# A vision layer's attention and experts on one core: SyncE sends a new tile table ahead of query loads, and waits for the sums' landing one pair of heads later

## The chip, the cores and the metric

The kernel runs on one core of one Trainium2 chip. The metric is device time in microseconds for one execution, as the median of several runs on the same chip. Engines are named as in the profile: PE is TensorE, ACT is ScalarE, DVE is VectorE, POOL is GpSimd, SP is SyncE, which here issues nearly all DMAs.

## The reference, cut to what matters

```python
def reference(x, ...):                       # x: [4, 64, 56, 56]
    h = tok_ref(x, ...)                      # gated 3x3 convolution -> [4, 3136, 64]
    h = layernorm(h + attn_ref(h, ...))      # 8 heads of 8, every token attends to 3136 keys
    h = layernorm(h + ffn_ref(h, ...))       # 16 experts, the best 2 of each token, own layernorm inside
    return h

def attn_ref(x, ...):
    scores = einsum('bihd,bjhd->bhij', q, k) / sqrt(8) + col_bias
    out = einsum('bhij,bjhd->bihd', softmax(scores, -1), v)
    return out @ Wo + bo

def ffn_ref(x, ...):
    topk_vals, topk_idx = top_k(x @ gate_w + gate_b, 2)
    expert_out = einsum('bsef,efh->bseh', relu(einsum('bsh,ehf->bsef', x, w1) + b1), w2) + b2
    y = x + sum(softmax(topk_vals)[..., None] * take(expert_out, topk_idx), 2)
    return layernorm(y) * gamma + beta
```

## The kernel before, in words

A first stage computes the convolution, the queries, keys and values. The attention stage (`fused_phase`) then runs over 28 chunks of 448 queries, seven for each of the four images. A chunk has four passes, one for each pair of heads. In a pass TensorE multiplies 24 tiles of 128 keys with the chunk's queries for both heads (L1395), ScalarE takes the exponential of each result from PSUM into `probs` (L1543), and TensorE multiplies that with the values into `p_mixed` (L1413), with a sum of the exponentials as one more row. A pass is 12 rounds of two key tiles. VectorE copies `p_mixed` out at the end of a pass (L1584).

Into this stream the kernel puts the rest of the layer as side work, a piece in a given round of a given pass. In the chunk after a chunk's attention, VectorE divides by the sums (from round 7 of the first pass, L1598), TensorE projects, VectorE normalises, and the routing picks two experts for each token. GpSimd then scatters the tokens to a buffer in HBM, `sorted_tokens`, sorted by expert (L1255). After four chunks, a group, VectorE computes a table of 44 tiles of 128 sorted tokens: for each its row in the buffer and its expert (round 7 of the last pass of chunks 4, 8, ... 24, L1755). In the next four chunks the tiles go through their experts' two layers, 11 tiles in a chunk: in rounds given by `STEP_AT` TensorE transposes a tile's tokens (L1456) and multiplies with the two weight matrices (L1460, L1464). The first step of a chunk lies in round 3 of the first pass, the next ones in rounds 6, 8 and 10. TensorE executes its matmuls in program order, so a transpose that waits for its tile holds the scores behind it.

All DMAs of this part but the gathers and scatters are issued by SyncE, one after the other, from a program written out in this order for each pass: store the outputs of finished tiles and load the tiles four further on (`tiles`), store finished blocks (`store_out`), load the next chunk's queries of this pair once the scores are done with the old ones (`load_queries`, or `load_keys` as well at the turn to a new image), store the mixed rows of the pass before (`store_mixed`, whose place in HBM is used for every chunk). At the end of a chunk come the last `store_mixed`, then after every fourth chunk the new table (`take_table`) with the loads of tiles 0 and 1, then `load_sums`, which reads the mixed rows back as numerators and denominators in four DMAs, then the loads of tiles 2 and 3. `take_table` sends the table to one partition (`trow`), waits for its landing and for the scatters; `load_tile` reads a row and an expert from there into a register (L1311, L1313) and issues the two DMAs (L1312 tokens, L1314 weights). `load_sums` ends with a wait for its own four DMAs, since the next chunk's first store would overwrite what they read.

The stage ends at L1212 with a barrier of all engines. A last stage then runs what is left of the experts, with its own program.

Of the kernel before, what the change touches and what calls it, by code (L numbers as in the profile page):

```python
# [44 lines left out]
PAIRS = H // 2  # L45
# [5 lines left out]
GROUP = 4  # L51
# [946 lines left out]
def runs(stage, n):  # L998

    return not isinstance(n, int) or stage[0] <= n <= stage[1]  # L1000
# [25 lines left out]
def side_count(n, p, r):  # L1026

    own = sum(side_events(n, a, b) for a in range(PAIRS) for b in range(ROUNDS) if (a, b) < (p, r))
    return done(ROUTE, n, 4) + done(EXPERTS, n, 3 * PER_CHUNK) + own
# [30 lines left out]
def fused_phase(k):  # L1060
# [15 lines left out]
    with ExitStack() as ctx:  # L1076
        def sem(name):
            return ctx.enter_context(nc.semaphore(name))
# [82 lines left out]
        num_in = sem("numerators_in")  # L1161
# [50 lines left out]
        with nc.Block() as block:  # L1212
# [64 lines left out]
            @block.sync  # L1277
            def _(sp):
                def load_keys(b, p):
                    at = b * H + 2 * p  # L1280
                    cut = N - TAIL
                    sp.dma_start(kst[p][0:HROWS, 0:N], k.d_k[at]).then_inc(k_in[p], 16)
                    sp.dma_start(kst[p][HROWS:P, 0:cut], k.d_k[at + 1, :, 0:cut]).then_inc(k_in[p], 16)
                    sp.dma_start(kst[p][HROWS:P, N:NP], k.d_k[at + 1, :, cut:N]).then_inc(k_in[p], 16)

                def keys_there(b, p):
                    sp.wait_ge(k_in[p], 48 * (b + 1))
                    sp.wait_ge(v_in[p], b + 1)

                def load_queries(n, p):  # L1290
                    at = n // NCH * H + 2 * p
                    c = n % NCH
                    sp.dma_start(qst[p][:], k.d_q[at:at + 2, :, c * CH:c * CH + CH].rearrange(
                        "h r n -> (h r) n")).then_inc(q_in[p], 16)

                def store_mixed(n, p):
                    sp.wait_ge(mx_out, n * PAIRS + p + 2)
                    sp.dma_start(k.d_mx[p], mixed[p][:]).then_inc(mx_stored[p], 16)

                def load_sums(n):  # L1300
                    for p in range(PAIRS):
                        sp.wait_ge(mx_stored[p], n * 16 + 17)
                    sp.wait_ge(o_rdy, n + 1)
                    rows = k.d_mx.rearrange("p (h g r) n -> (p h) g r n", h=2, g=2)
                    for g in range(2):
                        sp.dma_start(num[:, g, :], rows[:, g, 0:HD, :]).then_inc(num_in, 16)
                        sp.dma_start(den[:, g, :], rows[:, g, HD:HD + 1, :].to_broadcast([H, HD, CH])).then_inc(num_in, 16)
                    sp.wait_ge(num_in, n * 64 + 64)

                def load_tile(i):  # L1310
                    row = sp.value_load(trow[0:1, 2 * i:2 * i + 1], min_val=0, max_val=3 * REGION_ROWS - P)  # L1311
                    sp.dma_start(xs[i % 4][:], k.d_x[bass.ds(row, P), :]).then_inc(tile_in[i % 4], 16)  # L1312
                    e = sp.value_load(trow[0:1, 2 * i + 1:2 * i + 2], min_val=0, max_val=EXP - 1)  # L1313
                    sp.dma_start(wt[i % 4][:], k.d_w[bass.ds(e, 1)].rearrange("o p c -> (o p) c")).then_inc(tile_in[i % 4], 16)  # L1314

                def store_tile(i):
                    row = sp.value_load(trow[0:1, 2 * i:2 * i + 1], min_val=0, max_val=3 * REGION_ROWS - P)
                    sp.dma_start(k.d_x[bass.ds(row, P), :], ys[i % 4][:]).then_inc(y_stored[i % 4], 16)

                def tiles(n, p):  # L1320

                    for r in range(ROUNDS):
                        if (p, r) in STEP_AT and STEP_AT[p, r] >= 2:
                            i = (n - EXPERTS[0]) % GROUP * PER_CHUNK + STEP_AT[p, r] - 2
                            sp.wait_ge(side_out, side_count(n, p, r + 1))
                            store_tile(i)
                            if i + 4 < TILES:
                                load_tile(i + 4)

                def take_table(n):  # L1330

                    sp.wait_ge(tab_rdy, n // GROUP)
                    sp.dma_start(trow[:], table[:]).then_inc(tab_in, 16)
                    sp.wait_ge(tab_in, 16 * (n // GROUP))
                    sp.wait_ge(scattered, 128 * n)

                def store_out(n):
                    m = n - FINISH[0]
                    b, c = m // NCH, m % NCH
                    sp.wait_ge(out_rdy, m + 1)  # L1340
                    sp.dma_start(k.out[b, c * CH:c * CH + CH, :].rearrange("(t p) c -> p t c", p=TM),
                                 z[(n - 1) % 4][:]).then_inc(out_done[(n - 1) % 4], 16)

                for p in range(PAIRS):
                    sp.sem_inc(mx_stored[p], 1)
                for p in range(PAIRS):
                    load_keys(0, p)
                    load_queries(0, p)
                for n in range(ITERS):
                    new_keys = n and n % NCH == 0  # L1350
                    turn = n + 1 < ITERS and (n + 1) % NCH == 0
                    for p in range(PAIRS):
                        if p == 0 and new_keys:
                            keys_there(n // NCH, PAIRS - 1)
                            load_queries(n, PAIRS - 1)
                        if runs(EXPERTS, n):
                            tiles(n, p)
                        if p == 2 and runs(FINISH, n):
                            store_out(n)
                        if n + 1 < ITERS:  # L1360
                            sp.wait_ge(s_rdy, n * PER_IT + (p + 1) * UNITS)
                            if turn:
                                load_keys((n + 1) // NCH, p)
                                if p:
                                    keys_there((n + 1) // NCH, p - 1)
                                    load_queries(n + 1, p - 1)
                            else:
                                load_queries(n + 1, p)
                        if p + 1 < PAIRS:
                            store_mixed(n, p)  # L1370
                    store_mixed(n, PAIRS - 1)
                    if n % GROUP == 0 and n:
                        take_table(n)
                        load_tile(0)
                        load_tile(1)
                    load_sums(n)
                    if n % GROUP == 0 and n:
                        load_tile(2)
                        load_tile(3)

            @block.tensor
            def _(pe):
# [69 lines left out]
                def turn(pl, t):  # L1452
                    s, _, times = pl.tile(t)
                    pe.wait_ge(tile_in[s], times * 32 + 32)
                    pe.sem_inc(carrier_pe, 1)
                    nc.tensor.transpose(p_side[0:C, P:2 * P], xs[s][:], k.ident[:]).then_inc(side_in, 1)  # L1456
# [97 lines left out]
            def _(dve):  # L1554
# [211 lines left out]
                def take_second(pl, t):  # L1766
                    s, _, times = pl.tile(t)
                    if not isinstance(times, int) or times:
                        dve.wait_ge(y_stored[s], times * 16)
                        dve.sem_inc(carrier_dve, 1)  # L1770
                    v.tensor_tensor(ys[s][:], p_side[:, 2 * P:2 * P + C], wt[s][:, C + FF:2 * C + FF],
                                    ALU.add).then_inc(side_out, 1)
# [160 lines left out]
        def table_of(tile):  # L1933
            i = sum(tile >= stop for _, stop in LISTS)
            return trows[i], tile - (LISTS[i][0] if i else 0)
# [427 lines left out]
```

## Time and profile before

| | us |
|---|---|
| median of 3 runs | 2805.29 (2804.53 to 2807.23) |
| the profiled execution | 2805.56 |
| its span, first to last instruction | 2803.7 |
| PE busy | 2572.0 (92%) |
| ACT busy | 2456.7 (88%) |
| DVE busy | 1100.6 (39%) |
| POOL busy | 616.0 (22%) |

The mean granted clock of TensorE over the span is 0.952 of its full speed. The span is what the profiler sees between the first and the last instruction; the rest of the execution's time lies around it. Busy shares are averages over stages: the attention stage, from about 332 to 2627 us, is most of it. In the timelines each row has its start, its length, engine, line of the kernel, operation and tiles, how many instructions were merged into it, and in brackets the time that the engine stood idle before it and what ended that.

### The profile page before, as it was taken

To read this page: it belongs to the slowest core of one execution; us is meant where nothing else is said; L and a number is where in the kernel's file an instruction comes from. 1 tells how busy PE (TensorE), PEld (TensorE's weight loads), DVE (VectorE), ACT (ScalarE), POOL (GpSimd) and SP (SyncE) were. 2 spreads that over 40 slices of the span, in tenths; PEclk is the share of its full clock that TensorE was granted. 3 is DMA by queue.
4 is the path that set the end of the run, shared out by engine and by line. 5 is a ranking of instruction groups with operands and counts; after the bars stand their busy time and mean duration, and the time that the engine had idled before them with its cause. 6 is when DMAs were issued, how large, how long until landed. Compare 5 with 4: busy or idle time off the path is not lost. (4 is left out here: it accounts for less than half of the span.)

```text
span 2803.7 us, 63612 instructions
## 1 busy us (share of the span) xinstructions
PE 2572.0 (92%) x20845; PEld 808.9 (29%) x20845; DVE 1100.6 (39%) x3686; ACT 2456.7 (88%) x3272; POOL 616.0 (22%) x672
## 2 busy tenths in 40 slices
PE   7799699999999999999999999999999999999773
PEld 3344222222222222222222222222222222222352
DVE  7686302222222333333333333334333334333387
ACT  5566499999999999999999999999989999999521
POOL 5344001001111102222211222221222221122254
PEclk9899799999999999999999999999999999999755
DMA  5977600000123111222132222221232221222253
GB/s 129 266 203 179 170 25 22 27 26 30 42 59 96 52 51 54 65 57 63 52 85 70 55 60 61 56 57 53 75 83 59 60 63 43 61 55 64 73 126 73
DMA packets 263193, 210.27 MB, mean 75 GB/s; under 512 B 136296, under 2 KB 259048, under 8 KB 262344
## 3 DMA queue, kind: packets, MB, share of 16 engines
q1 hardware_dynamic: 237256, 184.16, 23.6%
q0 software_dynamic: 15136, 12.91, 2.5%
q10 hardware_dynamic: 10464, 9.01, 1.2%
q8 instruction: 175, 2.87, 0.4%
q14 instruction: 162, 1.33, 0.2%
HBM read 113.82 MB, written 100.71 MB: 77 GB/s over the span
## 5 line engine op out<-in xcount | busy, mean ns | idle before, releaser
L1543 ACT ACTIVATE probs<-p_scores 128x896 f32<-128x896 f32 x2688 | 2216.5, 1007 | 70.8 <-PE p_scores L1395 62.7
L1413 PE MATMUL p_mixed<-probs,stage_v 128*9 128x448 f32 x10752 | 1272.0, 545 | 13.4 <-DVE mixed L1584 10.9
L1395 PE MATMUL p_scores<-stage_q,stage_k 64*128 64x448 bf16 x5376 | 813.0, 358 | 48.7 <-ACT probs L1543 15.2
L1395 PEld LDWEIGHTS p_scores<-stage_q,stage_k 64*128 64x128 bf16 x5376 | 202.8, 93 | 1071.9 <-ACT probs L1543 970.9
L1255 POOL DMA_INDIRECT sorted_tokens<-x_token_major,sorted_rows x216 | 204.9, 949 | 1019.3 <-DVE sorted_rows L1722 961.8
L1761 DVE COPY tile_turned<-p_side 64x128 f32<-64x128 f32 x253 | 71.5, 283 | 669.7 <-PE p_side L1464 443.9
L1413 PEld LDWEIGHTS p_mixed<-probs,stage_v 128*9 128x9 f32 x10752 | 160.3, 88 | 349.2 <-issue 175.7
L1584 DVE COPY mixed<-p_mixed 128x448 f32<-128x448 f32 x112 | 69.6, 621 | 294.9 <-PE p_mixed L1413 294.3
L1244 POOL TENSOR_TENSOR block_out<-block_out,gamma 112x256 f32<-112x256 f32 x19 | 13.7, 722 | 652.0 <-DVE block_out L1651 652.0
L1236 POOL DMA_INDIRECT expert_rows<-sorted_tokens,sorted_rows x152 | 142.9, 940 | 59.6 <-issue 45.4
L540 PE MATMUL p_h<-gated_taps,tok_w 128*64 128x448 f32 x280 | 118.4, 559 | 7.0 <-DVE gated_taps L834 7.0
L687 ACT ACTIVATE gate_tanh<-p_s,tok_b_half 128x448 f32<-128x448 f32 x140 | 83.8, 633 | 45.9 <-DVE gated_taps L834 33.6
L518 PE MATMUL p_h<-padded_and_a_row_on,tok_w 128*64 128x448 f32 x224 | 103.6, 573 | 17.8 <-DVE padded_and_a_column_on L724 12.9
L2110 ACT ACTIVATE tile_turned<-p_scores 64x128 f32<-64x128 f32 x69 | 18.6, 271 | 108.1 <-PE p_scores L2039 58.9
L532 PE MATMUL p_s<-hidden,tok_w 64*128 64x448 f32 x280 | 83.1, 593 | 21.3 <-ACT hidden L673 19.8
L1460 PE MATMUL p_side<-tile_turned,tile_weights 65*128 65x128 f32 x506 | 100.3, 279 | 0.0
L1456 PE MATMUL p_side<-ident,tile_tokens 128*64 128x128 f32 x253 | 75.2, 297 | 27.0 <-DMA tile_weights<-expert_weights 13.5
L1600 DVE RECIPROCAL recips<-denominator_sums 64x112 f32<-64x112 f32 x108 | 90.7, 840 | 2.1
L1764 DVE TENSOR_SCALAR tile_hidden<-p_side 128x128 f32<-128x128 f32 x253 | 69.3, 274 | 46.7 <-PE p_side L1464 45.5
L1961 POOL DMA_INDIRECT expert_rows<-sorted_tokens,sorted_rows x72 | 69.7, 969 | 77.7 <-DMA sorted_tokens<-tile_outputs 42.7
L1464 PE MATMUL p_side<-tile_weights,tile_hidden 128*128 128x64 f32 x506 | 86.8, 253 | 0.0
L834 DVE SCALAR_TENSOR_TENSOR gated_taps<-gate_tanh,padded_and_a_row_on 128x448 f32<-128x448 f32 x112 | 76.5, 706 | 21.8 <-ACT gate_tanh L687 21.6
(269 smaller groups left out, 2168.2 us busy)
## 6 DMA issues: line engine op xcount, KB each, us to landing
tile_weights<-expert_weights SPq DMA_DIRECT2D x257, 128.0 KB
sorted_tokens<-zeros SPq DMA_DIRECT2D x28, 920.0 KB
mixed_rows<-mixed SPq DMA_DIRECT2D x112, 224.0 KB, 2.3
stage_q<-q_rows SPq DMA_DIRECT2D x112, 112.0 KB, 2.2
tile_tokens<-sorted_tokens SPq DMA_DIRECT2D x322, 32.0 KB
sorted_tokens<-tile_outputs SPq DMA_DIRECT2D x322, 32.0 KB
tile_weights<-expert_weights ACTq DMA_DIRECT2D x65, 128.0 KB
stage_k<-k_rows SPq DMA_DIRECT2D x16, 392.0 KB, 4.7
```

The costliest lines, as they stand in the source:

```text
L518: m = mm(p_h1[0:C, 0:CH], k.w1[:, s, :], window(slot_buf(b, s), c, TAPS_LO[s]), start=(s == 0), stop=(s == NSLOT - 1))
L532: mm(p_s[(NSLOT * it + s) % BANKS][:, 0:CH], k.w2[half, s, :], h1[half, :], start=True, stop=True).then_inc(s_sum, 1)
L540: m = mm(p_h[C:P, 0:CH], k.w3[:, s, :], ts[:, s, :], start=(s == 0), stop=(s == NSLOT - 1))
L687: a(th[:, i % 2, :], p_s[i % BANKS][:, 0:CH], ACT.Tanh, bias=k.b2[:, s:s + 1], scale=0.5).then_inc(th_rdy, 1)
L1236: nc.gpsimd.indirect_dma_start(yg[m % 2][:, a, t, :], None, k.d_x, bass.IndirectOffsetOnAxis(ap=pos[:, m, a, t:t + 1], axis=0)).then_inc(g ...
L1255: nc.gpsimd.indirect_dma_start(k.d_x, bass.IndirectOffsetOnAxis(ap=pos[:, j, a, t:t + 1], axis=0), k.x_tm[:, j * 4 + t, :], None).then_inc ...
L1395: m = mm(p_sc[u % AHEAD][:, h, 0:CH], kst[p][at, u * P:u * P + P], qst[p][at, :], start=True, stop=True)
L1413: m = mm(p_mx[o32:o32 + HD + 1, 0:CH], vst[p][:, h, t, :], probs[:, t % RING, h, :], start=(r == 0), stop=(r == ROUNDS - 1))
L1460: mm(p_side[:, 0:P], wt[s][0:C + 1, C:C + FF], xT[half_][:], start=True, stop=True).then_inc(side_in, 1)
L1464: mm(p_side[:, 2 * P:2 * P + C], hT[half_][:], wt[s][:, 0:C], start=True, stop=True).then_inc(side_in, 1)
L1543: a(probs[:, u % RING], p_sc[u % AHEAD][:, :, 0:CH], ACT.Exp).then_inc(e_rdy, 1)
L1600: normal(v.reciprocal(rec[:, at], dsum[:, at]))
```

## The change

`take_table` is cut in two. The send goes to the last pass of a chunk that ends a group, behind that pass's tile stores and loads and ahead of its query or key loads; the waits for its landing and for the scatters stay where the whole was. The wait for the four DMAs of the sums leaves `load_sums` and comes back in the next chunk, ahead of the first `store_mixed`. Nothing else changes; line numbers behind L1307 move by one to six.

```diff
                     for g in range(2):
                         sp.dma_start(num[:, g, :], rows[:, g, 0:HD, :]).then_inc(num_in, 16)
                         sp.dma_start(den[:, g, :], rows[:, g, HD:HD + 1, :].to_broadcast([H, HD, CH])).then_inc(num_in, 16)
-                    sp.wait_ge(num_in, n * 64 + 64)
...
-                def take_table(n):
+                def send_table(n):
 
                     sp.wait_ge(tab_rdy, n // GROUP)
                     sp.dma_start(trow[:], table[:]).then_inc(tab_in, 16)
+
+                def table_there(n):
+
                     sp.wait_ge(tab_in, 16 * (n // GROUP))
                     sp.wait_ge(scattered, 128 * n)
...
                         if runs(EXPERTS, n):
                             tiles(n, p)
+                        if p == PAIRS - 1 and n % GROUP == 0 and n:
+                            send_table(n)
                         if p == 2 and runs(FINISH, n):
                             store_out(n)
...
                         if p + 1 < PAIRS:
+                            if p == 0 and n:
+                                sp.wait_ge(num_in, n * 64)
                             store_mixed(n, p)
                     store_mixed(n, PAIRS - 1)
                     if n % GROUP == 0 and n:
-                        take_table(n)
+                        table_there(n)
                         load_tile(0)
                         load_tile(1)
                     load_sums(n)
```

SyncE, last pass of chunk 8, before the change (`stage_q` is a query load, `mixed_rows` the mixed store, `tile_table_row` the table in its partition; `side_taken`, `scores_ready` and `mixed_taken` count what VectorE and TensorE have finished):

```order
L1318 DMA sorted_tokens<-tile_outputs 128x64
L1293 DMA stage_q<-q_rows 128x448 [waits scores_ready]
L1298 DMA mixed_rows<-mixed 128x448 [waits mixed_taken]
L1333 DMA tile_table_row<-tile_table 1x44x2 [waits table_ready]
L1311 TENSOR_LOAD tile_table_row [waits tokens_scattered,table_in]
L1311 ISA x2
L1312 ISA
L1312 DMA tile_tokens<-sorted_tokens 128x64
```

and with it:

```order
L1317 DMA sorted_tokens<-tile_outputs 128x64
L1332 DMA tile_table_row<-tile_table 1x44x2 [waits table_ready]
L1293 DMA stage_q<-q_rows 128x448 [waits scores_ready]
L1298 DMA mixed_rows<-mixed 128x448 [waits mixed_taken]
L1310 TENSOR_LOAD tile_table_row [waits tokens_scattered,table_in]
L1310 ISA x2
L1311 ISA
L1311 DMA tile_tokens<-sorted_tokens 128x64
```

The send has moved ahead of the query load and the mixed store; the register load behind them keeps its waits.

SyncE, a few rows further, from the sums to the tokens of tile 2, before:

```order
L1306 DMA numerators<-mixed_rows 64x1x448
L1307 DMA denominators<-mixed_rows 64x1x448
L1311 TENSOR_LOAD tile_table_row [waits numerators_in]
L1311 ISA x2
L1312 ISA
L1312 DMA tile_tokens<-sorted_tokens 128x64
```

and with the change:

```order
L1306 DMA numerators<-mixed_rows 64x1x448
L1307 DMA denominators<-mixed_rows 64x1x448
L1310 TENSOR_LOAD tile_table_row
L1310 ISA x2
L1311 ISA
L1311 DMA tile_tokens<-sorted_tokens 128x64
```

The order is the same; the register load of tile 2 no longer waits for the sums.

SyncE at the end of the attention stage, before:

```order
L1306 DMA numerators<-mixed_rows 64x1x448
L1307 DMA denominators<-mixed_rows 64x1x448
L1212 UNCONDITIONAL_BRANCH [waits numerators_in]
L1986 UNCONDITIONAL_BRANCH [waits barrier_Pool_Activation_PE_DVE_SP_release]
L2009 TENSOR_LOAD tile_table_row
```

and with the change:

```order
L1306 DMA numerators<-mixed_rows 64x1x448
L1307 DMA denominators<-mixed_rows 64x1x448
L1212 UNCONDITIONAL_BRANCH
L1992 UNCONDITIONAL_BRANCH [waits barrier_Pool_Activation_PE_DVE_SP_release]
L2015 TENSOR_LOAD tile_table_row
```

The wait in front of the barrier is gone. The last stage has its own wait for these sums, on VectorE ahead of its fifth tile.

## Rows read from the trace of the kernel before

**Rows 1.** Windows: us, busy of each engine (instructions), granted clock, DMA share, GB/s.

```profile
332.00:2627.00 2295.00, 2211.44 (x18995) 604.23 (x18995) 752.90 (x2834) 2248.37 (x2827) 398.74 (x437) 0.99 0.21 56
```

**Rows 2.** Timeline of ACT, first pass of chunk 9: start, us, row, idle before.

```profile
1068.36 1.73 ACT L1543 ACTIVATE probs<-p_scores 128x896 f32<-128x896 f32 x2 [1.16 <-issue]
1071.56 6.62 ACT L1543 ACTIVATE probs<-p_scores 128x896 f32<-128x896 f32 x8 [1.48 <-PE p_scores L1395]
1079.23 5.06 ACT L1543 ACTIVATE probs<-p_scores 128x896 f32<-128x896 f32 x6 [1.05 <-PE p_scores L1395]
```

**Rows 3.** Timeline of PE, same stretch: the transposes of tiles 0 and 2.

```profile
1066.88 0.27 PE L1456 MATMUL p_side<-ident,tile_tokens 128*64 128x128 f32 x1 [1.69 <-DMA tile_weights<-expert_weights]
...
1077.36 0.27 PE L1456 MATMUL p_side<-ident,tile_tokens 128*64 128x128 f32 x1 [1.03 <-issue]
```

**Rows 4.** Timeline of SP's DMA issues, end of chunk 8 and start of chunk 9.

```profile
1052.29 6.44 SPq L1318 DMA_DIRECT2D sorted_tokens<-tile_outputs  x3
1058.78 0.43 SPq L1293 DMA_DIRECT2D stage_q<-q_rows  x1
1060.20 0.33 SPq L1298 DMA_DIRECT2D mixed_rows<-mixed  x1
1060.58 0.89 SPq L1333 DMA_DIRECT2D tile_table_row<-tile_table  x1
1063.43 0.37 SPq L1312 DMA_DIRECT2D tile_tokens<-sorted_tokens  x1
...
1069.28 0.57 SPq L1307 DMA_DIRECT2D denominators<-mixed_rows  x1
1074.12 0.34 SPq L1312 DMA_DIRECT2D tile_tokens<-sorted_tokens  x1
1075.22 0.34 SPq L1314 DMA_DIRECT2D tile_weights<-expert_weights  x1
```

**Rows 5.** Waits: who waited for whom, us in total, times, longest.

```profile
PE p_side L1456 <- DMA tile_weights<-expert_weights: 13.5, 7, 5.2
...
SPq L1311 <- DMA tile_table_row<-tile_table: 7.7, 6, 2.8
...
SPq L1212 <- DMA denominators<-mixed_rows: 3.0, 1, 3.0
```

**Rows 6.** Windows, ACT alone: sums over six tile 0 and five tile 2 stretches.

```profile
sum 71.00, ACT 55.47; mean ACT 9.25
...
sum 41.00, ACT 27.28; mean ACT 5.46
```

**Rows 7.** Timeline, end of the attention stage: last sum issued, next stage's first matmul.

```profile
2634.93 0.57 SPq L1307 DMA_DIRECT2D denominators<-mixed_rows  x1
...
2639.01 0.61 PE L2039 MATMUL p_scores<-ident,tile_tokens 128*64 128x128 f32 x2 [11.89 <-PEq L1212]
```

**Rows 8.** Timeline, end of chunk 8: VectorE's table, the last scatter, the next gather.

```profile
1054.56 0.15 DVE L1755 TENSOR_SCALAR tile_table<-tile_expert 44x1 int32<-44x1 f32 x1
...
1056.15 0.94 POOL L1255 DMA_INDIRECT sorted_tokens<-x_token_major,sorted_rows  x1 [0.31 <-issue]
1060.70 0.98 POOL L1236 DMA_INDIRECT expert_rows<-sorted_tokens,sorted_rows  x1 [3.60 <-DMA sorted_tokens<-tile_outputs]
```

**Rows 9.** End of chunk 20: timelines of SP and PE, and ACT's window.

```profile
2055.07 0.91 SPq L1333 DMA_DIRECT2D tile_table_row<-tile_table  x1
2059.76 0.37 SPq L1312 DMA_DIRECT2D tile_tokens<-sorted_tokens  x1
...
2063.12 0.39 PE L1456 MATMUL p_side<-ident,tile_tokens 128*64 128x128 f32 x1 [5.21 <-DMA tile_weights<-expert_weights]
...
2054.00:2070.00 16.00, 8.96 (x12) 0.79 0.47 116
```

**Rows 10.** Timelines of VectorE and ACT, first pass of chunk 7.

```profile
912.53 0.62 DVE L1598 TENSOR_TENSOR denominator_sums<-denominators 64x448 f32<-64x448 f32 x1 [4.01 <-DMA denominators<-mixed_rows]
...
916.83 1.73 ACT L1543 ACTIVATE probs<-p_scores 128x896 f32<-128x896 f32 x2 [0.91 <-PE p_scores L1395]
```

## The prediction

> **What bounds the kernel now.** I began with the busy time of each engine in windows. Over the attention stage (332 to 2627 us) ACT is busy 2248.37 of 2295 us [rows 1], so with the same exponentials to do the stage can lose at most 46.6 us. The question is which of ACT's idle moments SyncE causes.
>
> The timeline of ACT around the first chunk after a new table answers it. The table made in chunk 8 is used from chunk 9 on; there ACT stands idle three times, for 1.16, 1.48 and 1.05 us [rows 2]. TensorE's rows show why. Its transpose of tile 0 starts after 1.69 us of waiting for the DMA of tile_weights, and that of tile 2 after 1.03 us [rows 3]; TensorE runs its matmuls in order, so the scores behind such a transpose come late and ACT runs dry. SyncE's rows give the cause of each [rows 4]. The table leaves at 1060.58, after the mixed store, and tile 0's tokens can leave only at 1063.43, when the table has landed and been read. Tile 2's tokens leave at 1074.12, though the last sum was issued at 1069.28 and took 0.57: SyncE stood at the wait for the sums' landing.
>
> This happens at six places, the ends of chunks 4, 8, 12, 16, 20 and 24; SyncE's waits for the table number six [rows 5]. To price them I summed ACT over one stretch for each place. Around the tile 0 stall (735–746, 1062–1073, 1388–1399, 1724–1735, 2054–2070, 2386–2397 us) ACT is busy 55.47 of 71.00 us: **15.53 us idle**. Around the tile 2 stall, which five of the six places have (749–755, 1076–1082, 1400–1412, 1736–1747, 2398–2404), it is busy 27.28 of 41.00: **13.72 us idle** [rows 6]. Together that is 29.25 of the 46.6 us, and none of it is hidden, since ACT's work makes the stage.
>
> A third place is the stage's end. All engines meet at a barrier there, and SyncE's list has 3.0 us of waiting for denominators at L1212, the stage's last line [rows 5]. The last sum is issued at 2634.93 and takes 0.57; the first matmul of the next stage starts at 2639.01, after 11.89 us of idle time [rows 7]. SyncE arrives last, held by data that only the fifth tile of the next stage needs.
>
> **The table, sent earlier.** In the place shown the send moves from 1060.58 to where the query load now starts, 1058.78 [rows 4]. From table to tokens took 2.85 us (1063.43 − 1060.58), so the tokens can leave at 1061.63. The mixed store ends at 1060.53, and between one DMA of a tile and the next SyncE needs 0.76 us (1075.22 − 1074.12 − 0.34), so the store does not end last. Tile 0 comes 1.80 us earlier; TensorE waited 1.69. TensorE's 13.5 us of waiting for tile_weights hold one wait of 5.2 us and 8.3 us for five of this kind and a small one, some 1.6 each [rows 5]. At the end of chunk 4 no tiles run, the table leaves earlier still and the gain is about 2.1. So these five stalls go.
>
> The send's own wait is free: VectorE writes the table's last column at 1054.56 [rows 8], 4 us before SyncE comes to the send. Behind it the query load and the mixed store move back by its 0.89 us of issue. The query load is for the same pair of the next chunk, three pairs of heads away. It would end at 1058.78 + 0.89 + 0.43 = 1060.10, just ahead of the store at 1060.20, which waits for VectorE anyway. What could be late next is the scatter's landing, waited for at the same point. The last scatter's issue ends at 1057.09; the nearest row for a landing in this memory is the gather that starts at 1060.70 [rows 8], 2.0 us after the issue of the last tile store ended (1052.29 + 6.44) [rows 4]. So the scatter lands at about 1059.1, before the table's 1060.8, and I put it at nothing; rival B is the other bound.
>
> The end of chunk 20 is different. Key loads for the next image stand ahead of the table, which took 4.69 us to tokens (2055.07 to 2059.76) [rows 9]. Sent ahead of the keys it lands in time, and the store ends last: at about 2055.98 with the table's 0.91 ahead of it, tokens 0.76 later at about 2056.8, 2.96 us earlier than now. Of TensorE's wait of 5.21 us, 2.25 are left. ACT lost 7.04 there (16.00 − 8.96) [rows 9]; in proportion 3.0 remain. Bounds: 1.7 (in the place shown ACT's first idle moment is 0.5 us shorter than TensorE's wait [rows 2, 3]) and 5 (tile 0 still queues behind the keys).
>
> The table's term: 15.53 − 3.0 = **12.5 us**.
>
> **The wait for the sums, moved.** Tile 2's load now follows the sums at once. In the place shown the last sum's end, 1069.85, comes 1.80 earlier at 1068.05; tokens leave at 1068.8 and weights 1.10 later at 1069.9. From weights to transpose took 2.14 us (1075.22 to 1077.36) [rows 3, 4], so tile 2 would be there at 1072.0 with nothing ahead of it. The sums land at about 1071.5 (SyncE moved on some 3.5 us after their issue), and the tile behind them needs perhaps another 1.4 us (160 KB at the 116 GB/s of the busiest stretch [rows 9]): 1072.9 at the latest. TensorE will want it at 1077.36 − 1.03, less the 2.64 us of ACT's first two idle moments: 1073.7. It holds by 0.8 us even so, which gives all of the second stall, **13.7 us**. In its new place the wait is free: the next chunk's first store comes a whole pair of heads later.
>
> At the other chunk ends SyncE's next deed after the landing is a query load or a tile store that is due later anyway: 0 there. At the stage's end SyncE arrives 3.0 us earlier and the last stage shifts as a whole, since the tiles it starts with were loaded long before: **3.0 us**.
>
> **Sum.** 12.5 + 13.7 + 3.0 = 29.2 us. The profiled execution took 2805.56 us (span 2803.7), 0.27 above the median shown; 2805.56 − 29.2 = **2776.4 us**. With 1.7 left at chunk 20's end it is 2775; with 5 left there and 1 us back at each of five tile 2 stalls, 2783. The runs shown spread by some 1.5 us to either side.
>
> **Rivals.**
> A. Tile 2 stays late. The sums are four DMAs of short rows with tile 2's transfers right behind, and 0.8 us of slack rests on a landing that I only estimate. If the stall stays whole, 13.7 come back: 2790. The 4.69 us of the table behind the keys [rows 9] speak for such queueing. The Trainium skill (DMA: Bandwidth & Descriptors, section Queues, rings and completion order) has each DMA engine consume the descriptors of one issuing queue in ring order. That is a rule against this part of the change, because an earlier issue then doesn't overtake the sums; by it the time could go up to the 2790, without it 2776. Chance 0.06.
> B. The scatter's landing takes the table's place. No row says when it landed, only that it was before SyncE's first register load at about 1062.6. If just then, tile 0 gains nothing: 2805.56 − 16.7 = 2789. Against it stand the 2.0 us of the nearest store. Chance 0.06.
> C. ACT is fed late by something else once these waits go. With half of the sum left, 2791; with almost none, 2803. Against: each idle moment is tied to a tile's wait. Chance 0.05, 0.03 of it for almost none.
> D. Slower. VectorE waits for the sums in round 7 of the next chunk. If tiles 2 and 3 (320 KB) take DMA time from them, VectorE is late for the tile events behind that wait, and TensorE for VectorE. In chunk 7 VectorE waited 4.01 us there and ACT then lost 0.91 [rows 10], so some 3 us are slack. To eat the gain each of six places must lose over 4.9 us, that is, the sums must come about 8 us after VectorE wants them; at 9 us it is 2812. Against: 320 KB at 116 GB/s are 2.8 us. Chance 0.03.
>
> **How the numbers follow.** The forecast has 0.80. Range 2772 to 2787: its bounds with the runs' spread, and A or B by half (2783) with the same. 0.2% (5.6 us) is about what a measurement of this kernel can tell from no change. Faster by more than that: the forecast, A, B and the first part of C, 0.94; within it, the rest of C, 0.03; slower, D, 0.03.
>
> **What would show it.** In the changed profile the table's sends start ahead of the query load; TensorE's wait for tile_weights falls from 13.5 to about 2.5 us, all at one place; ACT's idle time in the stage is near 20 us; SyncE has no wait at the stage's end, and the first matmul after it comes after about 9 us instead of 11.89. The prediction is wrong if TensorE still waits over 1 us for tile 2, if tile 0's tokens still leave nearly 3 us after the mixed store, or if VectorE waits over 4 us for the denominators at these places.

## The result and the profile after

The changed kernel takes 2772.98 us (median of 4 runs, 2768.75 to 2776.34), the kernel before 2806.08 in the same comparison: a ratio of 0.9882 with an interval of 0.9865 to 0.9899. The profiled execution took 2775.2 us with a span of 2773.3, against 2805.56 and 2803.7. Of the 30.4 us between the spans, 29.2 lie in the attention stage: from its first exponential to the last stage's first matmul it lasts 2277.08 us instead of 2306.25.

Windows of the changed kernel over the stage, with the columns of [rows 1]:

```profile
332.00:2600.00 2268.00, 2205.58 (x18993) 604.51 (x18989) 753.01 (x2835) 2246.40 (x2827) 399.06 (x437) 1.00 0.21 57
```

ACT does the same 2,827 instructions in 2246.40 us and is idle for 21.6 us, where it was idle for 46.6. So the time was not taken out of ACT's work (2248.37 us before [rows 1]); it was idle time of ACT.

The timeline of SP's DMA issues at the end of chunk 8, the place of [rows 4]:

```profile
1048.17 6.44 SPq L1317 DMA_DIRECT2D sorted_tokens<-tile_outputs  x3
1054.66 0.89 SPq L1332 DMA_DIRECT2D tile_table_row<-tile_table  x1
1055.59 0.45 SPq L1293 DMA_DIRECT2D stage_q<-q_rows  x1
1056.10 0.42 SPq L1298 DMA_DIRECT2D mixed_rows<-mixed  x1
1057.64 0.35 SPq L1311 DMA_DIRECT2D tile_tokens<-sorted_tokens  x1
...
1063.46 0.57 SPq L1307 DMA_DIRECT2D denominators<-mixed_rows  x1
1065.35 0.34 SPq L1311 DMA_DIRECT2D tile_tokens<-sorted_tokens  x1
```

The table leaves ahead of the query load. Tile 0's tokens leave 1.12 us after the mixed store's issue ends (1057.64 − 1056.52; before, 2.90 us: 1063.43 − 1060.53), and tile 2's tokens 1.32 us after the last sum's (1065.35 − 1064.03; before, 4.27).

The timelines of PE and ACT of the same stretch, to be held against [rows 2, 3]:

```profile
1061.08 0.27 PE L1462 MATMUL p_side<-ident,tile_tokens 128*64 128x128 f32 x1
...
1069.09 0.30 PE L1462 MATMUL p_side<-ident,tile_tokens 128*64 128x128 f32 x1
```

```profile
1056.41 19.63 ACT L1549 ACTIVATE probs<-p_scores 128x896 f32<-128x896 f32 x24
```

Neither transpose has a bracket any more, and ACT runs 24 exponentials without a gap where it stood idle three times.

The waits of the changed kernel, with the columns of [rows 5]:

```profile
DVE denominator_sums L1604 <- DMA denominators<-mixed_rows: 44.7, 14, 7.9
...
PE p_side L1462 <- DMA tile_weights<-expert_weights: 2.9, 1, 2.9
```

TensorE's 13.5 us in seven waits have become 2.9 in one, at the end of chunk 20. VectorE's waits for the sums are as long as before (44.4 us in 14). SyncE has no wait for the table at its register loads and none for denominators. That tells that the scatters, too, had landed when SyncE came to that point: rival B is out.

The timeline at the stage's end, for [rows 7]:

```profile
2607.63 0.57 SPq L1307 DMA_DIRECT2D denominators<-mixed_rows  x1
...
2609.01 0.60 PE L2045 MATMUL p_scores<-ident,tile_tokens 128*64 128x128 f32 x2 [9.19 <-PEq L1212]
```

TensorE's idle time there fell from 11.89 to 9.19 us, 2.7 less.

What is left stands at the end of chunk 20, the place of [rows 9]. The timelines of SP, PE and ACT:

```profile
2030.87 0.90 SPq L1332 DMA_DIRECT2D tile_table_row<-tile_table  x1
...
2032.35 0.93 SPq L1283 DMA_DIRECT2D stage_k<-k_rows  x1
...
2034.61 0.42 SPq L1298 DMA_DIRECT2D mixed_rows<-mixed  x1
2036.14 0.35 SPq L1311 DMA_DIRECT2D tile_tokens<-sorted_tokens  x1
2037.26 0.35 SPq L1313 DMA_DIRECT2D tile_weights<-expert_weights  x1
...
2040.10 0.27 PE L1462 MATMUL p_side<-ident,tile_tokens 128*64 128x128 f32 x1 [2.86 <-DMA tile_weights<-expert_weights]
...
2042.37 1.73 ACT L1549 ACTIVATE probs<-p_scores 128x896 f32<-128x896 f32 x2 [3.11 <-PE p_scores L1401]
2044.90 11.55 ACT L1549 ACTIVATE probs<-p_scores 128x896 f32<-128x896 f32 x14 [0.80 <-PE p_scores L1401]
```

From the issue of the weights to the transpose that waits for them it takes 2.84 us here (2040.10 − 2037.26); ACT loses 3.91 us. At the other five places the trace shows one idle moment of ACT, 0.30 us at tile 2 of chunk 25. So the six places cost 4.2 us of ACT's time, where they cost 29.25 [rows 6].

### The profile page after: what moved, and what is told of

Its sections match the earlier page's. It is cut to its first block and busy times, and to the rows that moved or that the text cites. A ratio compares the mean times of both kernels' runs of the same rounds, so it can differ in the third digit from the quotient of the medians.

```text
span 2773.3 us, 63619 instructions
## 1 busy us (share of the span) xinstructions
PE 2565.2 (92%) x20845; PEld 809.5 (29%) x20845; DVE 1100.5 (40%) x3686; ACT 2454.6 (89%) x3272; POOL 615.5 (22%) x672
## 5 line engine op out<-in xcount | busy, mean ns | idle before, releaser
L1549 ACT ACTIVATE probs<-p_scores 128x896 f32<-128x896 f32 x2688 | 2214.5, 1011 | 46.6 <-PE p_scores L1401 39.3
L1244 POOL TENSOR_TENSOR block_out<-block_out,gamma 112x256 f32<-112x256 f32 x19 | 13.7, 723 | 634.8 <-DVE block_out L1657 634.8
L687 ACT ACTIVATE gate_tanh<-p_s,tok_b_half 128x448 f32<-128x448 f32 x140 | 83.6, 633 | 45.2 <-DVE gated_taps L834 33.1
L1466 PEld LDWEIGHTS p_side<-tile_turned,tile_weights 65*128 65x128 f32 x506 | 82.0, 202 | 8.5 <-issue 8.5
```

The lines of the kernel that those rows point to most:

```text
L687: a(th[:, i % 2, :], p_s[i % BANKS][:, 0:CH], ACT.Tanh, bias=k.b2[:, s:s + 1], scale=0.5).then_inc(th_rdy, 1)
L1466: mm(p_side[:, 0:P], wt[s][0:C + 1, C:C + FF], xT[half_][:], start=True, stop=True).then_inc(side_in, 1)
L1549: a(probs[:, u % RING], p_sc[u % AHEAD][:, :, 0:CH], ACT.Exp).then_inc(e_rdy, 1)
```

## The experiments

The theory: the stage loses what ACT idles behind tile 0 and tile 2 at six places, and at the stage's end; the early send removes the first, the moved wait the other two, and the two parts add up. For every kernel, one more reading was taken from its trace, in the same view: windows of ACT over six stretches that hold the six places (720–752, 1045–1085, 1374–1412, 1705–1745, 2030–2070, 2360–2400 us), 230 us in all. Each such reading is of one execution. In `keys_last` an idle moment of 0.39 us at chunk 20 lies just ahead of its stretch, so its six places come to 1.4 us.

| kernel | us | kernel before | ratio (interval) | ACT idle in 230 us |
|---|---|---|---|---|
| `table_alone` | 2789.17 | 2797.16 | 0.9970 (0.9959 to 0.9981) | 23.0 |
| `wait_alone` | 2782.22 | 2797.16 | 0.9945 (0.9931 to 0.9958) | 17.6 |
| `last_wait` | 2794.12 | 2797.16 | 0.9990 (0.9980 to 0.9999) | 28.3 |
| `change_again` | 2769.90 | 2795.89 | 0.9911 (0.9896 to 0.9926) | 5.2 |
| `sums_last` | 2782.23 | 2795.89 | 0.9951 (0.9937 to 0.9965) | 17.6 |
| `keys_last` | 2761.12 | 2795.89 | 0.9879 (0.9864 to 0.9894) | 1.0 |
| `before_again` | 2795.57 | 2796.42 | 1.0001 (0.9991 to 1.0010) | 26.2 |
| `change_third` | 2770.17 | 2796.42 | 0.9912 (0.9898 to 0.9926) | 2.5 |

### The early send alone: table_alone

The change, with the wait back in its old place:

```diff
                         sp.dma_start(den[:, g, :], rows[:, g, HD:HD + 1, :].to_broadcast([H, HD, CH])).then_inc(num_in, 16)
+                    sp.wait_ge(num_in, n * 64 + 64)
...
-                            if p == 0 and n:
-                                sp.wait_ge(num_in, n * 64)
                             store_mixed(n, p)
```

> The table's early send alone; SyncE still waits for the sums inside load_sums. Theory (the parts add up): TensorE's wait for tile 0 goes at five places and falls from 5.21 to 2.9 us at the end of chunk 20, as in the changed kernel, where ACT then lost 3.91 us of the 15.53. Tile 2 still waits, since the sums' landing only comes as much earlier as the table. Gain 11.6 us against before, within 2 us: about 2794. Rival (one stall hides the other): the time won at tile 0 is handed back at tile 2, which then waits longer by what tile 0 no longer takes; gain under 5 us, 2801 or more. Both expect the 3 us at the stage's end to remain.

It gains 8.0 us (5 to 11 by its interval): less than the theory's 11.6, more than the rival's 5. SP, PE and ACT at the end of chunk 8, from its timelines:

```profile
1055.44 0.35 SPq L1312 DMA_DIRECT2D tile_tokens<-sorted_tokens  x1
...
1061.27 0.57 SPq L1307 DMA_DIRECT2D denominators<-mixed_rows  x1
...
1066.23 0.34 SPq L1312 DMA_DIRECT2D tile_tokens<-sorted_tokens  x1
...
1058.79 0.27 PE L1461 MATMUL p_side<-ident,tile_tokens 128*64 128x128 f32 x1
...
1069.47 0.27 PE L1461 MATMUL p_side<-ident,tile_tokens 128*64 128x128 f32 x1 [2.55 <-issue]
...
1071.41 1.73 ACT L1548 ACTIVATE probs<-p_scores 128x896 f32<-128x896 f32 x2 [2.47 <-PE p_scores L1400]
1073.88 1.73 ACT L1548 ACTIVATE probs<-p_scores 128x896 f32<-128x896 f32 x2 [0.75 <-PE p_scores L1400]
1076.20 1.73 ACT L1548 ACTIVATE probs<-p_scores 128x896 f32<-128x896 f32 x2 [0.60 <-PE p_scores L1400]
```

Tile 0's transpose no longer waits. But tile 2's load still stands behind the sums' landing (1066.23, 4.39 us after the last sum's issue ended): TensorE waits 2.55 us there, where it waited 1.03 [rows 3]. Over the five places with such a wait, TensorE's waits grow little, to 11.0 us from 9.9 (10.6 in `before_again`). What grows is what ACT loses behind them: 17.5 us instead of 13.72 [rows 6] (11.6 in `before_again`); at tile 0 it still loses 4.7. So what is won at tile 0 is handed back in part at the next tile.

The second and third idle moment have a cause of their own. Windows of PE in the same kernel (us, PE busy, granted clock, DMA share, GB/s):

```profile
1066.00:1068.00 2.00, 0.92 (x8) 1.00 0.07 16
1068.00:1070.00 2.00, 0.53 (x5) 1.00 0.30 82
1070.00:1072.00 2.00, 2.00 (x18) 0.77 0.24 66
1072.00:1074.00 2.00, 2.00 (x12) 0.50 0.14 30
1074.00:1076.00 2.00, 2.00 (x18) 0.87 0.26 68
```

After the wait the granted clock falls to 0.50, the lower level (1.2 GHz), and eight `p_mixed` matmuls take 1.68 us instead of 0.94. TensorE, busy all the time, then feeds ACT too slowly. In this trace the clock fell behind four of the five waits at tile 2, and there ACT lost 16.0 us for 9.4 of waiting; behind the fifth, in chunk 17, it stayed at 1.00, and ACT lost 1.55 us for 1.60. In the first trace of the kernel before it fell behind two of these five waits, in `before_again` behind one. So the part handed back is mostly the price of the lower clock in this execution; that the early send makes it fall more often is not shown.

### The moved wait alone: wait_alone, and only its last part: last_wait

`wait_alone` is the kernel before with the wait moved as in the change and the table sent as before. `last_wait` drops the wait only behind the last chunk's sums:

```diff
-                    sp.wait_ge(num_in, n * 64 + 64)
+                    if n + 1 < ITERS:
+                        sp.wait_ge(num_in, n * 64 + 64)
```

> The moved wait alone; the table is sent where it was. Theory: the five stalls at tile 2 go (13.7 us) and the stage's end comes 2.7 us earlier, tile 0's stalls stay (ACT idle 15.5 us in the six stretches). Gain 16.4 us, about 2790. Rival (tile 2's load queues behind the sums in the ring): part of the stall stays, over 0.5 us at most places, and the gain is under 12 us, 2794 or more.

> Only the wait behind the last of the 28 sums is left out (VectorE has its own wait for them in the last stage). Theory: SyncE was the last at the barrier, so the idle time ahead of the last stage's first matmul falls by 2.7 us from 11.89 to 9.2 and so does the total: about 2803. Rival (another engine or the loading of the next stage's code holds the barrier): no change in that idle time, 2806.

`wait_alone` gains 14.9 us, nearer to its theory's 16.4 than to the rival's 12, and `last_wait` 3.0, where its theory had 2.7. In both, the first matmul after the stage comes after 9.2 us; tile 2's waits are gone in the first but for 0.68 us of ACT in chunk 5, and tile 0's stay: the waits of `wait_alone` hold

```profile
PE p_side L1457 <- DMA tile_weights<-expert_weights: 12.6, 6, 4.9
```

So the moved wait does what the prediction said of it, whether or not the table is early. ACT's windows show how the parts go together: 28.3 us idle with neither part (`last_wait`), 23.0 with the send, 17.6 with the wait, 5.2 with both (`change_again`). Alone the parts take away 5.2 and 10.7; together 23.0. By these executions the two together are worth more than their sum. The same kernel differs from one trace to another by 2 to 3 us in this column (28.3 and 26.2 with neither part, 5.2 and 2.5 with both), and by where the clock fell. The measured medians, 8.0 + 14.9 = 22.9 against 26.0, have intervals too wide to tell these apart. So that the parts do not add up is suggested, not shown.

### The tiles ahead of the sums: sums_last

The change, with the order of two steps exchanged:

```diff
                         load_tile(0)
                         load_tile(1)
-                    load_sums(n)
-                    if n % GROUP == 0 and n:
                         load_tile(2)
                         load_tile(3)
+                    load_sums(n)
```

> The changed kernel, with tiles 2 and 3 loaded ahead of the four sums instead of behind them: the price of late sums. Theory (rival D of the prediction, from chunk 14 of the changed kernel, where VectorE waited 4.6 us for the sums and ACT lost 2.8): the sums come 4.4 us later, VectorE waits some 5 us in the chunks after the six tables, ACT loses 2 to 3 us in each, 12 to 18 us slower than the changed kernel. Rival (VectorE has that much slack): within 3 us of it. In both, tile 2's weights land about 2.1 us after their issue instead of the 3.1 seen in chunk 25, if it is the sums ahead in the queue that delayed them there.

It is 12.3 us slower than `change_again`, within the theory's 12 to 18: the chain that rival D names, from late sums to VectorE, TensorE and ACT, made to happen. The timelines of SP, VectorE, PE and ACT in chunk 25:

```profile
2377.68 0.57 SPq L1307 DMA_DIRECT2D denominators<-mixed_rows  x1
...
2381.41 0.62 DVE L1603 TENSOR_TENSOR denominator_sums<-denominators 64x448 f32<-64x448 f32 x1 [4.61 <-DMA denominators<-mixed_rows]
...
2383.84 0.27 PE L1461 MATMUL p_side<-ident,tile_tokens 128*64 128x128 f32 x1 [1.54 <-DVE tile_outputs L1776]
2385.71 1.73 ACT L1548 ACTIVATE probs<-p_scores 128x896 f32<-128x896 f32 x2 [1.49 <-PE p_scores L1400]
2390.05 2.54 ACT L1548 ACTIVATE probs<-p_scores 128x896 f32<-128x896 f32 x3 [0.55 <-PE p_scores L1400]
```

The sums come some 4 us later, VectorE waits 4.61 us for them, TensorE 1.54 for VectorE, and ACT loses 2.0. Windows of ACT over the six places, in this kernel and then in `change_again`:

```profile
sum 230.00, ACT 212.39; mean ACT 35.40
```

```profile
sum 230.00, ACT 224.77; mean ACT 37.46
```

The 12.4 us between them are the measured 12.3. At five places VectorE waits 4.4 to 5.2 us; in chunk 21 only 1.56, and the 1.7 us lost there stand behind TensorE's wait for tile 0 (3.16 us instead of 2.52). Whether tile 2 lands sooner with no sums ahead of it, this run does not tell: its transpose comes 5.3 us or more after the weights' issue and never waits. In the order that the change keeps, sums first, VectorE waits 0.56 us in chunk 9 (1067.57, idle 0.56) and 0.57 in chunk 25.

### The last pair's keys behind the tiles: keys_last

The change, and at the turn to a new image the key load of the last pair goes behind the tile loads (at the ends of chunks 6, 13 and 20, the first two of them with no new table):

```diff
                             if turn:
-                                load_keys((n + 1) // NCH, p)
+                                if p + 1 < PAIRS:
+                                    load_keys((n + 1) // NCH, p)
...
                         load_tile(2)
                         load_tile(3)
+                    if turn:
+                        load_keys((n + 1) // NCH, PAIRS - 1)
```

> The changed kernel, with the last pair's key loads at the turn to a new image (three DMAs, chunks 6, 13 and 20) issued after the sums and tile loads instead of ahead of them. Theory (DMAs of one queue wait for each other): tile 0 after chunk 20 and the sums after chunks 6 and 13 no longer stand behind 784 KB of keys. TensorE's wait of 2.9 us in chunk 21 goes, VectorE's waits for the sums in chunks 7 and 14 (4.0 and 4.6 us) go, and with them ACT's idle time there (3.9, 1.8 and 2.8 us in the changed kernel): 8 us faster than the changed kernel. Rival (the keys cost only at chunk 20): 3 to 4 us. Second rival (they come too late for SyncE's wait at the head of the next chunk, and tile stores stand behind that): no gain or a loss.

It takes 2761.12 us, 8.8 less than the change beside it: the fastest kernel here. Its timelines at the end of chunk 20:

```profile
2020.61 1.30 SPq L1298 DMA_DIRECT2D mixed_rows<-mixed  x1
2023.06 0.35 SPq L1311 DMA_DIRECT2D tile_tokens<-sorted_tokens  x1
2024.17 0.35 SPq L1313 DMA_DIRECT2D tile_weights<-expert_weights  x1
...
2026.46 0.27 PE L1465 MATMUL p_side<-ident,tile_tokens 128*64 128x128 f32 x1 [0.92 <-DMA tile_weights<-expert_weights]
...
2027.94 4.27 ACT L1552 ACTIVATE probs<-p_scores 128x896 f32<-128x896 f32 x5 [0.39 <-PE p_scores L1404]
```

In `change_again`, the change beside it, TensorE waits 2.52 us here and ACT loses 3.51; now it is 0.92 and 0.39. Most of that is the earlier request: without the keys to issue first, SyncE sends tile 0's tokens 3.90 us after the table (2023.06 − 2019.16) instead of 5.20. From the weights' issue to the transpose it is 2.29 us, against 2.59 there, 2.84 in the first trace of the change and 2.53 in `change_third`. That fits a cost of the keys ahead of it, but does not prove one: at chunk 12's end, with no keys near, the same step takes 2.85 us in this trace. The sums gain at the other turns: the timeline of VectorE in chunk 7, to be held against [rows 10], shows

```profile
899.60 0.62 DVE L1607 TENSOR_TENSOR denominator_sums<-denominators 64x448 f32<-64x448 f32 x1 [0.26 <-DMA denominators<-mixed_rows]
```

where it waited 4.01 us, and ACT has no idle moment behind it, nor in chunk 14, where VectorE still waits 1.58. In `change_again` VectorE waits 4.24 and 4.89 us for the sums in these two chunks, and ACT loses 1.70 (1.14 + 0.56) and 2.64 (1.86 + 0.61 + 0.17) behind it. With the 3.8 us of the six places (5.2 to 1.4) that makes 8.2 of the 8.8 us, as the theory had it.

### Twice the change, once the kernel before: change_again, before_again, change_third

> The changed kernel once more, on the chip of the two runs beside it. Theory (the two parts work together: alone each leaves a stall that the other would have covered, 8.0 and 14.9 us measured): the whole gives clearly more than their sum of 22.9 us, 27 to 33. Rival (the first measurement was high by the spread of its four runs, and the parts add): 23 us.

> The kernel before, unchanged, timed against itself and profiled, on the chip of the runs beside it. Theory: the 10 us between its first times (2806) and the later ones (2796) lie ahead of the attention stage and in stalls that are not SyncE's; from the first exponential to the last stage's first matmul it takes 2302 to 2306 us as in its first profile, with 28 to 30 us of ACT's idle time at the six places. Rival: the stalls at the six places are smaller there by 7 us, which is why the change gave 26 us instead of 33. Against itself: ratio 1.000 within 0.002.

> The changed kernel a third time, beside the kernel before with its own profile. Theory: 28 us, within 2, as the two profiles of one chip give for the attention stage (29.2 us). Rival: 33 us as first measured, or 23 us, the sum of the two parts alone.

The first comparison had given 33.1 us (28 to 38 by its interval). These two give 26.0 and 26.3 (21 to 29), and the kernel before against itself no difference. `change_again` lies between its theory (27 to 33) and its rival (23), and its interval takes in parts of both; `change_third` is what its theory said (28 within 2). For `before_again` both missed: its stage takes 2300.45 us, where 2302 to 2306 were expected, and ACT's idle time at the six places is some 3 us smaller than in the first trace, not 7. Of the 12.3 us between the spans of the two traces of the kernel before, 6.3 lie ahead of the first exponential. The traces are closer to each other: from the first exponential to the last stage's first matmul, 2306.25 to 2277.08 us in the first pair, 29.2 less; 2300.45 to 2271.35 in the pair of the third, 29.1 less. At the six places and the stage's end the readings name 25.0 + 2.7 = 27.7 us of the first, and 23.7 + 2.6 = 26.3 of the other. So the gain is some 26 to 29 us. The rest of the 33.1 is not in any step of the change that a trace shows, and where it came from stays open.

## Why the prediction was right, and where steps of it missed

The forecast was 2776.4 us, 29.2 less than the profiled execution; the time is 2772.98, which is 33.1 less than the kernel before beside it, and the stage is shorter by 29.2. The cause was the forecast's: SyncE's two waits held tiles 0 and 2, TensorE held the scores behind them, and ACT ran dry. Step by step:

- **The table, sent earlier (12.5).** Right in the place of [rows 4]: the send's own wait, the query load and the scatter cost nothing, and five of six stalls at tile 0 are gone. At the end of chunk 4, where SyncE comes early, the send does wait for VectorE, 8.7 us, and nothing there was late for it. What ends last had been put wrongly: the store, not the table. Tile 0's tokens leave 1.12 us behind the store's issue in chunk 8 and 1.11 in chunk 20, though the table's issue began 1.86 us ahead of that end in the one and 4.16 in the other; the estimate was 0.76. Little hung on it in chunk 8: the table's 2.85 us would have ended 0.13 earlier.
- **Chunk 20's end (3.0 left).** 3.91 are left. TensorE's wait was put at 2.25 us and is 2.86. The tokens left when forecast, 1.10 us ahead of TensorE's coming to the transpose (2037.24 − 2036.14; forecast 2057.91 − 2056.8); the mis-sized term is the landing, 3.96 us from the tokens' issue to the transpose (2040.10 − 2036.14), where 3.36 had been read [rows 9]. The step from TensorE's wait to ACT's loss came out, 7.04 / 5.21 of 2.86 is 3.9, but it hangs on the clock: in `change_third`, where it stayed at 1.00, 2.47 us of waiting cost ACT 1.94. The bounds, 1.7 and 5, hold both.
- **The wait for the sums, moved (13.7).** The stalls at tile 2 are gone, and `wait_alone` shows that this part does it. The margin was thin, as forecast. In chunk 25 tile 2's weights leave at 2370.14 and the transpose starts at 2373.28, 3.14 us later and after 0.44 of waiting; with nothing ahead it took 2.14 [rows 3, 4]. It cost ACT 0.30 us, at one of five places. The Trainium skill (DMA: Bandwidth & Descriptors, section Queues, rings and completion order) has each DMA engine consume one queue's descriptors in ring order. The landings behind the keys fit it (2.53 to 2.84 us in three traces of the change against 2.29 in `keys_last`); those behind the sums differ among themselves, and in chunk 5 of `wait_alone`, with the same four sums ahead, the step took 2.17 (740.46 to 742.63, after 0.73 of waiting). So that the 3.14 was rival A's queueing behind the sums is not shown, and what delayed that tile stays open.
- **The stage's end (3.0).** 2.7 in the trace; `last_wait` alone gained 3.0.
- **The sum.** The parts were priced one by one and added. That gave the right total, since the idle moments of both were read from one trace and both went. How near it came is in part luck: the idle moments hold what the lower clock took in that one execution, and in `before_again` the same six places cost 26.2 us and not 29.25; the two later comparisons gave 26.0 and 26.3 us. The price of the send without the other part did not hold: `table_alone` loses at tile 2 part of what it wins at tile 0. Its 12.5 show in ACT's windows with the moved wait beside it (17.6 to 5.2).
- **Rival D's slack.** "Some 3 us" of VectorE's wait were said to be free; `sums_last` shows 2.6 (4.61 − 2.04), and the two chunks of `change_again` after a turn 2.5 and 2.3 (4.24 − 1.70, 4.89 − 2.64). Counted like this, chunk 7 before shows 2.5 too: ACT stands idle a second time there, for 0.56 us at 921.17, which the prediction left out. The order that the change keeps never comes near it at the six places. Rival C had no place: what ACT lost at the six places did not come back elsewhere (25.0 us less there, and 25.0 less in the whole stage).

## What to carry to other kernels

Where one engine's idle time makes a stage's length, sum that engine's idle moments by their place, and tie each to the wait that ended it; the sum prices a change that removes all of them, for the execution that was read; a second trace of the same kernel tells how far the sum moves. A change that removes only the first of two stalls in a row can be worth less, since more can be lost at the second, so ask of each part what it is worth alone. Where one engine issues transfers one after the other, what is needed soonest goes first: here that meant the table ahead of queries, sums ahead of the next tiles, and keys that nobody needs yet behind all of them.

## What the runs showed of the hardware

A wait of TensorE was followed by a stretch at the lower clock in several places, and that stretch cost ACT further time. Windows of PE in the changed kernel at the end of chunk 20, where TensorE waited 2.86 us:

```profile
2038.00:2040.00 2.00, 0.00 (x0) 1.00 0.71 194
2040.00:2042.00 2.00, 1.90 (x11) 0.63 0.42 106
2042.00:2044.00 2.00, 2.00 (x12) 0.52 0.60 155
2044.00:2046.00 2.00, 2.00 (x26) 1.00 0.29 95
```

and in `change_third`, the same kernel at the same place, where it waited 2.47 us:

```profile
2030.00:2032.00 2.00, 0.02 (x2) 1.00 0.82 241
2032.00:2034.00 2.00, 1.50 (x13) 1.00 0.44 111
2034.00:2036.00 2.00, 2.00 (x26) 1.00 0.48 138
```

In the first the granted clock is 0.52 to 0.63 for four microseconds after the wait, close to the lower level (1.2 GHz); in the second it stays at 1.00 (2.4 GHz). ACT lost 3.91 us behind the one and 1.94 behind the other. Two pairs are closer in length. In `change_again`, at the same place, a wait of 2.52 us was followed by 0.56 and 0.58, and ACT lost 3.51, where `change_third` lost 1.94 behind 2.47. In chunk 9 of the kernel before, TensorE's wait for tile 0 was 1.69 us with 2.64 lost by ACT [rows 2, 3], and in `before_again`, where the clock stayed at 1.00, 1.67 us with 1.66 lost. So, with waits of almost the same length, the fall of the clock cost ACT 1.0 us in the second pair and some 1.5 in the first. The length of the wait alone does not tell whether it falls: 2.88 us at tile 2 of chunk 13 in `last_wait` left it at 1.00, and 2.19 us at tile 2 of chunk 5 in `table_alone` were followed by 0.67 and 0.50.
